# Weighted columns on GpSimd, and three pieces of TensorE work reordered, in a decoder layer

## The diff under test

GpSimd gets the columns of the last quarter of a group in the three rounds; VectorE waits for them once, before it overwrites the one-hot columns. In the TensorE program the variance of the second norm stands one gather piece earlier, the mean of the group ahead one step of Z later, and four output products of the last round's group move from the end of that round to the first two pieces of the last gather. The output products in the next two quarters of that gather go from two to three a piece.

```diff
+            def wcols_last(g):
+
+                pool.wait_ge(s_wcol, g * NQ + NQ - 1)
+                pool.wait_ge(s_a, g * NBANK + (NQ - 2) * 2 + BASE)
+                c = slice((NQ - 1) * QP, NQ * QP)
+                for r, rows in enumerate(half_rows):
+                    last = nc.gpsimd.tensor_tensor(
+                        wcol[rows, (NQ - 1) % 2, :, r * NB:(r + 1) * NB, :],
+                        oh_col[rows, :, c].unsqueeze(1).broadcast_to([SLOTS, 3, NB, QP]),
+                        w3[rows, :, c].unsqueeze(2).broadcast_to([SLOTS, 3, NB, QP]), ALU.mult)
+                last.then_inc(s_wcol, 1)
+
+            for g in range(GROUPS - 1):
+                wcols_last(g)
...
                 best(mixers, 0)
-                wcols(experts, 3)
                 best(mixers, 1)
...
                     wkv3(ahead)
+                dve.wait_ge(s_wcol, experts * NQ + NQ)
                 col(mixers)
...
-            def outp_rest(g, first_b, count):
+            def outp_rest(g, first_b, count, r=1):
 
                 for b in range(first_b, first_b + count) if g >= 0 else ():
-                    last = nc.tensor.matmul(ps_out[1][:, 0:D], A[:, 1, b, :], ue[:, b, :], start=False, stop=b == NB - 1,
+                    last = nc.tensor.matmul(ps_out[r][:, 0:D], A[:, r, b, :], ue[:, b, :], start=False, stop=b == NB - 1,
...
                 outp_rest(experts - 1, 12, 2)
+                var(mixers, 1)
                 gather(experts, 3, 0)
                 outp_rest(experts - 1, 14, 2)
-                var(mixers, 1)
                 gather(experts, 3, 1)
...
                 z_step(mixers, 1)
+                z_step(mixers, 2)
                 if ahead is not None:
                     mean(ahead, 0)
-                z_step(mixers, 2)
                 z_step(mixers, 3)
...
-                outp(experts, 3)
+                if ahead is not None:
+                    outp(experts, 3)
                 slots(mixers)
...
-            for n in range(3):
+            for piece in range(PIECES):
+                outp_rest(GROUPS - 2, 12 + 2 * piece, 2, 0)
+                gather(GROUPS - 1, 0, piece)
+            for n in range(1, 3):
                 for piece in range(PIECES):
-                    outp_rest(GROUPS - 2, 2 * (n * PIECES + piece), 2)
+                    outp_rest(GROUPS - 2, 3 * ((n - 1) * PIECES + piece), 3)
                     gather(GROUPS - 1, n, piece)
```

## What the kernel has to compute

```python
h = silu(hidden @ W_up.T + b_up)
h = h @ W_down.T + b_down
# 8 best of each key half, then the 8 best of 64 sums, for each of 8 heads
sc, pk = lax.top_k(all_scores, 8)
indices = take_along_axis(all_indices, pk)
z = einsum('btd,bthkd->bthk', h, down_embed[indices])
z = silu(z * softmax(sc))
out = einsum('bthk,bthkd->btd', z, up_embed[indices])
x = layernorm(x + out)
```

## Baseline

| | before |
|---|---|
| time, median of 3 | 396.76 us (393.51 to 397.88) |
| profiled execution, its time | 396.61 us |
| its span | 394.8 us |
| TensorE matmul busy | 348.8 us (88%) |
| VectorE busy | 285.4 us (72%) |
| ScalarE busy | 174.5 us (44%) |
| GpSimd busy | 16.8 us (4%) |
| share of TensorE in the chain that ended last | 65% |
| share of VectorE in it | 19% |

### Its profile

How to read it: one execution, slowest core, us unless ns; L and a number is a source line. 1 busy time by engine, 2 the same in 40 slices (tenths; PEclk the granted TensorE clock), 3 DMA queues, 4 the chain that set the end, 5 groups by cost and what they waited for, 6 DMA issues and landing times.

```text
span 394.8 us, 13032 instructions
## 1 busy us (share of the span) xinstructions
PE 348.8 (88%) x5693; PEld 299.3 (76%) x5700; DVE 285.4 (72%) x957; ACT 174.5 (44%) x334; POOL 16.8 (4%) x26
## 2 busy tenths in 40 slices
PE   7768972987999979999899889999898999998796
PEld 7647852667978768899787779898777889867695
DVE  2497669979462899999776889997979935734301
ACT  2353462750223588910143788601437961302700
POOL 8003000030000000000000000000000000000000
PEclk9969996895559999999899999999999999955999
DMA  8910000072199100730994002806990065992000
GB/s 262 352 70 28 27 2 1 1 314 120 26 199 212 25 28 2 307 125 5 193 200 91 3 0 91 341 5 105 198 155 4 2 207 228 201 187 57 3 15 27
DMA packets 76968, 43.62 MB, mean 111 GB/s; under 512 B 68976, under 2 KB 74096, under 8 KB 74608
## 3 DMA queue, kind: packets, MB, share of 16 engines
q1 hardware_dynamic: 75504, 42.00, 42.3%
q10 hardware_dynamic: 1408, 0.80, 0.9%
HBM read 24.83 MB, written 1.18 MB: 66 GB/s over the span
## 4 chain that ended last, share of the span: by engine, by line
PE 65%; DVE 19%; ACT 8%; issue 5%; DMA 1%; POOL 1%; POOLq 0%; DVEq 0%; SPq 0%
PE bank L1126 44%; PE bank L1317 8%; PE bank L1247 7%; DVE sidx L858 4%; PE bank L1298 3%; ACT Z L567 3%; DVE sval L853 2%; DVE rstd L761 2%; PE bank L1221 2%; DVE wcol L973 1%; ACT A L601 1%; DMA oh_row<-a_scratch 1%; DVE sc L874 1%; PE bank L1313 1%; DVE pk L884 1%
## 5 line engine op out<-in xcount | busy, mean ns | idle before, releaser
L1126 PEld LDWEIGHTS bank<-Z,oh_row 128*64 128x64 bf16 x3072 | 68.2, 130 | 13.8 <-issue 13.8
L1126 PE MATMUL bank<-Z,oh_row 128*64 128x16 bf16 x3072 | 71.6, 207 | 5.0 <-issue 4.3
L567 ACT CAST Z<-bank 128x512 bf16<-128x512 f32 x96 | 50.0, 604 | 7.7 <-PE bank L1126 6.6
L1126 PE MATMUL bank<-hT,deT 128*128 128x256 f32 x128 | 37.5, 420 | 9.0 <-DVE sidx L858 8.7
L973 DVE TENSOR_TENSOR wcol<-oh_col,w 64x1536 bf16<-64x1536 bf16 x32 | 30.4, 951 | 17.5 <-PE bank L1126 17.0
L1126 PEld LDWEIGHTS bank<-hT,deT 128*128 128x128 f32 x128 | 31.7, 305 | 13.5 <-issue 11.1
L1317 PE MATMUL bank<-ue,A 128*128 128x256 f32 x160 | 38.2, 389 | 0.0
L1317 PEld LDWEIGHTS bank<-ue,A 128*128 128x128 f32 x160 | 36.7, 307 | 0.6
L1126 PE MATMUL bank<-aa,wup 128*128 128x256 f32 x128 | 33.4, 424 | 3.0 <-DVE aa L763 2.9
L1126 PEld LDWEIGHTS bank<-aa,wup 128*128 128x128 f32 x128 | 27.2, 216 | 8.0 <-issue 3.5
L1247 PE MATMUL bank<-ue,A 128*128 128x256 f32 x96 | 31.5, 454 | 0.0
(11 more groups left out here) (165 smaller groups left out, 534.2 us busy)
## 6 DMA issues: line engine op xcount, KB each, us to landing
oh_row<-a_scratch SPq DMA_DIRECT2D x16, 1024.0 KB, 8.4
ue<-up_embed SPq DMA_DIRECT2D x1, 2048.0 KB, 10.8
xT<-xT_in SPq DMA_DIRECT2D x4, 256.0 KB, 2.8
vT<-ctxT_in SPq DMA_DIRECT2D x4, 256.0 KB, 3.9
wup<-W_upT SPq DMA_DIRECT2D x1, 1024.0 KB, 7.3
deT<-down_embed_T SPq DMA_DIRECT2D x1, 1024.0 KB, 6.8
wa<-attn_WT SPq DMA_DIRECT2D x1, 512.0 KB, 4.0
wdn<-W_downT SPq DMA_DIRECT2D x1, 512.0 KB, 7.9
```

Source lines behind the costliest of these rows:

```text
L567: nc.scalar.copy(Z3[:, part, 2 * n:2 * n + 2, :].rearrange("p b t -> p (b t)"), ps_ring[n % 4][:, :]).then_inc(s_zpart[part], 1)
L1126: return nc.tensor.matmul(out_, lhsT, rhs, start=start, stop=stop)
```

## On the chip

Change in run time: +2.1%.

| | before | after |
|---|---|---|
| time, median (lowest to highest) | 395.19 us (393.51 to 397.88) | 402.97 us (401.64 to 403.92) |
| ratio to before, 95% interval | | 1.0211 (1.0162 to 1.0261) |
| span of the profiled execution | 394.8 us | 401.2 us |

The kernel became slower by 7.8 us (the median before is that of 4 runs, with one more run beside the kernel after). The page of the profile after: the span, busy times by engine, and the chain that ended last by engine.

A forecast was written before the change was run, and what follows sets the result against it. TensorE, busy 88% of the span, was taken to set the pace; GpSimd stalls +8.5, VectorE -0.8, variance -2.9, mean +0.5, last round -0.5 gave about +5 us: 401.5 us predicted, range 391 to 409 us.

The forecast's parts named there:

- Main cause: In three rounds, GpSimd needs about 7.1 us for a quarter's columns but has 4.3 us; TensorE stands still 8.5 us.
- GpSimd's rate: For the last quarter's columns, 3.5 us per product of 1536 elements, from about 1.26 us for 512; the doubtful term.
- The rival: GpSimd makes bfloat16 products twice as fast, 3.6 us, no stall; kernel about 392 us; chance of over 1% faster 0.22.
- The sum: Whole kernel: +8.5 - 0.8 - 2.9 + 0.5 - 0.5 = about +5 us.
- VectorE's relief: In the rounds, VectorE is freed of 1.9 us each, but TensorE hardly waits for it there: 0.8 us gained.
- Variance one piece earlier: Before the up projection, all 2.9 us of TensorE's three waits for the normalised rows come back.
- Mean one step later: At TensorE's 2.7 us wait for Z, the move fills some, but ScalarE's squares come later: nothing, or 1 us lost.
- Last round: Four output products move into the last gather; only a short wait of about half a microsecond goes.

## Afterwards

### Why the prediction was right, and where it missed

The prediction said 401.5 us, slower by 4.7 us, and the kernel took 402.97 us, slower by 7.8 us (the median before is 395.19 us with one more run). The way and the main cause were as forecast: GpSimd delivers a group's last columns too late, and TensorE stands still for them. What was not as forecast is that TensorE's clock fell behind each standstill, and the size of three other terms.

- **Main cause, right.** It argued that GpSimd needs about 7.1 us for a quarter's columns, may start only when the fourth spread is done, and has 4.3 us until the seventh spread wants them, so that TensorE stands still for 8.5 us in three rounds. Measured: 6.25, 7.07 and 6.25 us a quarter, and 7.7 us of waits for GpSimd. That this is the cause of the slower time is shown by runs: with the columns back on VectorE and the rest of the change kept the kernel took 393.8 us (0.999 of the kernel before), with the columns alone moved it took 409.2 us (1.041), and with GpSimd making the second quarter instead, which it can do early, 395.1 us (1.002).
- **GpSimd's rate, a little pessimistic.** It took 3.5 us for a product of 1536 elements, less than plain proportion gives (3.8 us), without a reason for the difference; undisturbed the product took 3.1 us. The rival, twice the rate in bfloat16, would have needed about 1.8 us and did not come true. The 7.07 us of the second round were not foreseen: VectorE's work held one product up.
- **Missed: the clock after each standstill.** The sum priced a standstill at its own length. TensorE's granted clock fell in or after each of the three, to 0.50 for some 9 us in the first round and to 0.56 or 0.57 for 4 us in the other two. The stretch from the first spread to the first Z grew by 12.5 us in all, 4.8 us more than the waits. With the columns back on VectorE the clock was 1.00 in these stretches of all rounds.
- **VectorE's relief, small as said.** It counted 0.8 us. The 1.9 us a round that VectorE is freed of bought nothing that could be seen: putting them back left the stretch from the first spread to the first Z at 50.7 us, as it was before the change.
- **Variance one piece earlier, right on the wait and worth more.** It expected all 2.9 us of TensorE's wait for the normalised rows back. That wait is gone, and from a group's first gather product to the up projection the three rounds are 2.9 us shorter. From the up projection to the first spread they are 1.9 us shorter too, which the sum left out. Most of that, 1.6 us, is the second round's: before, TensorE stood still for 1.20 us ahead of that up projection, which then took 8.7 us at a clock of 0.81; after, it took 7.0 us at 1.00. That the missing standstill kept the clock up is likely and not shown by itself: with the columns alone moved the standstill stayed, and of the second and third rounds one again had a slow projection (0.80), while in the four profiles with the variance moved neither had one.
- **Mean one step later, mis-sized.** It counted nothing, or 1 us lost. With the columns on VectorE, the kernel took 393.8 us with this move and 390.4 us without, so the move costs 3.4 us; in the traces the stretch from the first Z to the output is longer by about 1.4 us in each of two rounds. Nor did the move fill any of the 2.7 us that TensorE waited for Z at that place, as was argued: in these two runs that wait is 2.8 us with the move and without. The prediction named the mechanism of the loss, ScalarE's squares coming later, but not what hangs on it: ScalarE takes its work in order, waited 2.14 us instead of 0.80, and the next Z for TensorE stood behind.
- **Last round, low.** It counted 0.5 us. The way from the third round's output to the last gather is 1.8 us shorter, but not all of that was the kernel's gain: the output products that left it are done in the last gather. With the variance and this part alone the kernel gained 3.8 us (390.4 us, 0.991 of the kernel before); how much of it is this part no run shows. The gain was hidden by the columns and the mean.

That the total came so near is in part luck, as the missed terms partly cancelled: 4.8 us of slow clock and about 3 us for the mean were not in the sum, while the way from the up projection to the first spread came out 1.9 us shorter and the last round's 1.3 us shorter than was counted, and the stretch from the last gather to the last output happened to be 1.5 us shorter in the profile after. In six profiles, of this kernel, the one before and four variants, that stretch took 46.0 to 49.7 us, in no order with the change.

### What to carry to other kernels

Before moving work to a slower engine, take the two times that bound it: when its inputs or its buffer come free, and when the consumer asks. Here 6.3 us did not fit into 4.3 us at the end of a stage, while the same work fitted easily at its beginning, even at the 7.6 us that it took there. And price a standstill of TensorE above its own length, by what its clock does afterwards in the trace: here 4.8 us on top of 7.7 us.

When a matmul is moved in TensorE's program, look at the place of its consumer in the other engines' programs: ScalarE kept the old order, so the move made it wait, with all that was queued behind.

### What the runs showed of the hardware that was not expected

GpSimd and VectorE held each other up. VectorE's timeline after, second round, while GpSimd's products ran (219.95 to 227.02 us):

```profile
222.29 1.86 DVE L790 TENSOR_TENSOR_SCAN y<-gates,bb 128x512 f32<-128x512 f32 x1
224.19 3.38 DVE L792 TENSOR_TENSOR y<-y,xT 128x512 f32<-128x512 f32 x1
```

The scan took 1.86 us and the addition 3.38 us; before they took 1.21 and 0.69 us. The addition ended about half a microsecond after GpSimd's second product, and GpSimd's pair took 7.07 us instead of 6.25. With GpSimd making the second quarter's columns instead, a product of VectorE took 3.74 us instead of 0.95, and a cast of 64 elements 2.96 us instead of 0.19. The Trainium skill, in "SBUF — State Buffer", section "SBUF: two separate sides", says that the two engines share a pair of ports under an exclusive lock, held for a whole instruction by whichever starts first, when VectorE reads two inputs in SBUF or runs in a two-port mode. These traces agree: the addition here, and that product and that cast of VectorE, all end within about their own usual length after a product of GpSimd ends. VectorE's delay lengthened no wait of TensorE for this `y` (0.6 us in all, as before), but GpSimd's was on the path: in this round TensorE waited 3.32 us for the columns, in the other two 2.15 and 2.19 us.

The same wait of TensorE, 1.20 us before the up projection, was followed by a lower clock in one round and not in the other: in the kernel before, the up projection then took 8.7 us (clock 0.81) in the second round and 7.0 us (1.00) in the third. The windows of the two, in the kernel before (window, length, busy us by engine, then clock, DMA share, GB/s):

```profile
195.10:203.80 8.70, 8.68 (x33) 7.37 (x34) 8.19 (x23) 4.59 (x11) 0.00 (x0) 0.81 1.11 246
278.60:285.60 7.00, 6.95 (x32) 6.14 (x33) 6.63 (x19) 4.41 (x11) 0.00 (x0) 1.00 1.19 229
```
